# A row laid into PSUM by ScalarE in place of an identity product: the output stage of a graph layer

**Profiler page.** One profiled execution on the slowest core, in us unless ns is written; L12 is line 12 of the kernel. 1 busy time (PEld: TensorE's weight loads), 2 busy tenths in 40 slices (PEclk: granted clock), 3 DMA queues, 4 the chain that ended last, 5 costly groups with the idle time before them and its releaser, 6 DMA issues. The chain is left out here.

```text
span 2215.2 us, 34794 instructions
## 1 busy us (share of the span) xinstructions
PE 1811.0 (82%) x6863; PEld 1123.4 (51%) x6864; DVE 1382.6 (62%) x2648; ACT 1089.6 (49%) x2759; POOL 993.6 (45%) x1104
## 2 busy tenths in 40 slices
PE   7999954888788887887887887888788889945997
PEld 3444423555454554554554554555454548833665
DVE  5755435666766776676676666667666767973111
ACT  3444422555555554554555555555555558962221
POOL 3111243555555555555555555555555504422442
PEclk9999977888988999988888899889899899977999
DMA  7555673666666666666666566666666607961110
GB/s 243 188 187 193 209 218 111 180 183 181 194 170 188 186 190 188 187 180 182 178 188 189 168 184 192 182 175 193 180 186 190 180 26 198 242 182 36 57 57 28
DMA packets 215275, 374.91 MB, mean 169 GB/s; under 512 B 33761, under 2 KB 139466, under 8 KB 215162
## 3 DMA queue, kind: packets, MB, share of 16 engines
q0 software_dynamic: 70592, 232.25, 36.6%
q1 hardware_dynamic: 140522, 139.01, 21.1%
q10 hardware_dynamic: 4080, 2.76, 0.4%
HBM read 311.06 MB, written 63.65 MB: 169 GB/s over the span
## 5 line engine op out<-in xcount | busy, mean ns | idle before, releaser
L967 POOL DMA_INDIRECT arena<-kv_rows,source x816 | 784.7, 962 | 700.2 <-PE PACC L1116 463.6
L1096 PE MATMUL PQ<-block_rows,arena 128*128 x1664 | 579.2, 442 | 99.2 <-DVE arena L1254 38.2
L1017 ACT ACTIVATE block_rows<-PACC x832 | 319.9, 385 | 668.7 <-PE PACC L1116 246.0
L1110 PE MATMUL PACC<-arena 128*128 (+1 forms) x1664 | 626.0, 461 | 19.1 <-DVE PACC L1328 8.0
L1096 PEld LDWEIGHTS PQ<-block_rows,arena 128*128 128x128 f32 x1664 | 336.1, 217 | 184.9 <-issue 129.2
L1268 DVE TENSOR_TENSOR arena<-arena,PSM 128x1056 f32<-128x1056 f32 x208 | 259.2, 1247 | 112.8 <-remote 79.7
L1116 PEld LDWEIGHTS PACC<-arena 1*128 1x128 bf16 x832 | 76.1, 92 | 480.8 <-issue 480.8
L1110 PEld LDWEIGHTS PACC<-arena 128*128 128x128 f32 x1664 | 280.8, 207 | 62.6 <-issue 44.7
L1254 DVE TENSOR_TENSOR arena<-PQ,arena 128x1024 f32<-128x1024 f32 x208 | 254.1, 1222 | 53.0 <-issue 24.6
L1116 PE MATMUL PACC<-arena 1*128 1x1 bf16 x832 | 144.0, 173 | 167.0 <-ACT block_rows L1017 152.7
L520 PE MATMUL PP<-w_project,arena 128*128 128x512 f32 x588 | 264.9, 600 | 3.6 <-DVE arena L682 3.6
(11 more groups left out here) (267 smaller groups left out, 2050.1 us busy)
## 6 DMA issues: line engine op xcount, KB each, us to landing
arena<-rel_rows SPq DMA_DIRECT2D x104, 256.0 KB
arena<-kv_rows,source POOLq DMA_INDIRECT x832
kv_rows<-arena SPq DMA_DIRECT2D x49, 260.0 KB
w_project<-chunk_tables SPq DMA_DIRECT2D x52, 132.0 KB
xn_rows<-arena SPq DMA_DIRECT2D x49, 128.5 KB
xn_rows<-arena SPq DMA_DIRECT2D x49, 128.0 KB, 1.9
mix_v_rows<-arena SPq DMA_DIRECT2D x49, 128.0 KB
mix_k_rows<-arena SPq DMA_DIRECT2D x49, 128.0 KB
```

Of the source, the lines that this page charges most:

```text
L967: nc.gpsimd.indirect_dma_start(out=RING[:, u * GROUP + j, :], out_offset=None, in_=m.kv_d[:, :], in_offset=bass.IndirectOffsetOnAxis(ap=m. ...
L1017: nc.scalar.activation(m.QA[:, ds(w // 4, AW)], PA[:, ds(bank(w % 4), AW)], ACT.Copy).then_inc(shut, 1)
L1096: ins = nc.tensor.matmul(PQ[:, q % 2, j * D:(j + 1) * D], OHT[:, q // 2, 4 * (q % 2) + j, :], m.QA[:, ds(start, D)], start=True, stop=True)
L1110: nc.tensor.matmul(PA[:, ds(bank(v % 4), AW)], OH[:, q // 2, 4 * (q % 2) + j, :], m.arena[:, ds(place + (4 * q + j) * KVW + D, AW)], start ...
```

**Starting point.**

| | before |
|---|---|
| three timed executions | 1881.85, 1885.6 and 3244.26 us, median 1885.6 us |
| span of the profiled execution | 2215.2 us |
| PE, PEld, DVE, ACT, POOL busy over the span | 82%, 51%, 62%, 49%, 45% |
| slices 6 and 7 of 40, PE busy in tenths, PEclk | 5 and 4 tenths, 7 and 7 |
| output phase, first to last of its products | 1831.1 to about 1963 us of the span |

**Reference program.**

```python
xn = _layernorm(x)
# gnn: o = attn_out @ Wo;  y = o + xn;  layernorm(y) * gamma + beta
# mix: out = heads(q, context) @ Wout;  layernorm(out) * gamma
x = x + gnn(xn, ...) + mix(xn, ...)          # called x1 in the kernel
x = x + ffn(_layernorm(x), ...)              # routed rows get y * weight + xn2, the rest xn2
```

**Patch.** The identity product goes. In its place ScalarE copies the normalised row into the PSUM bank (`lay`), and the two Wo products add to it. The two halves get banks of their own: three buffers for the first half (PG) and two for the second (PM), where there were four for both. TensorE opens the three PG banks once, ahead of the loop, with a product of zeros. The base row of the output moves from ScalarE to GpSimd.

```diff
-        PO = ctx.enter_context(nc.psum_tensor("POO", [P, 4, 512], F32))
+        PG = ctx.enter_context(nc.psum_tensor("POG", [P, 3, 512], F32))[:, :, 0:D]
+        PM = ctx.enter_context(nc.psum_tensor("POM", [P, 2, 512], F32))[:, :, 0:D]
...
-                need(sp, o_made, b - 3)
+                need(sp, laid, b - 3)
                 sp.dma_start(NI[:, b % 4, :], m.xn_d[b * P:(b + 1) * P, :]).then_inc(n_in[b % 4], 16)
...
+            def base(b):
+                pool.wait_ge(lined, 2 * b + 2)
+                if b >= 4:
+                    pool.wait_ge(base_out[b % 4], b // 4 * 16)
+                nc.gpsimd.tensor_scalar(BASE[:, b % 4, :], X1(b), LINE[:, b % 4, 1:2], LINE[:, b % 4, 0:1],
+                                        ALU.mult, ALU.add).then_inc(base_made, 1)
...
             def squares(b):
...
-                for k in range(2):
+                for k, half in enumerate((PG[:, b % 3, :], PM[:, b % 2, :])):
...
-            def base(b):
-                act.wait_ge(lined, 2 * b + 2)
-                if b >= 4:
-                    act.wait_ge(base_out[b % 4], b // 4 * 16)
-                nc.scalar.activation(BASE[:, b % 4, :], X1(b), ACT.Identity, scale=LINE[:, b % 4, 1:2],
-                                     bias=LINE[:, b % 4, 0:1]).then_inc(base_made, 1)
+            def lay(b):
+                act.wait_ge(n_in[b % 4], (b // 4 + 1) * 16)
+                need(act, scaled, 2 * (b - 3) + 1)
+                need(act, squared, 2 * (b - 3) + 2)
+                nc.scalar.activation(PG[:, b % 3, :], NI[:, b % 4, :], ACT.Copy).then_inc(laid, 1)
...
             for s in range(NB + 2 * AHEAD):
                 if s < NB:
                     copy(s)
...
                     second(s - 2 * AHEAD)
-                    base(s - 2 * AHEAD)
+                if s + 1 < NB:
+                    lay(s + 1)
...
             def mix(b):
-                need(pe, x1_made, b - 3)
-                need(pe, squared, 2 * (b - 3))
-                pe.wait_ge(n_in[b % 4], (b // 4 + 1) * 16)
-                nc.tensor.matmul(PO[:, b % 4, 0:D], m.ident[:, :], NI[:, b % 4, :], start=True, stop=False)
                 pe.wait_ge(at_copied, b + 1)
+                pe.wait_ge(laid, b + 1)
                 for k in range(2):
-                    nc.tensor.matmul(PO[:, b % 4, 0:D], ATQ[:, b % 3, k * P:(k + 1) * P], m.Wo[:, k, :], start=False, stop=(k == 1))
+                    nc.tensor.matmul(PG[:, b % 3, :], ATQ[:, b % 3, k * P:(k + 1) * P], m.Wo[:, k, :], start=False, stop=False,
+                                     skip_group_check=True)
+                need(pe, x1_made, b - 1)
                 for k in range(2):
-                    ins = nc.tensor.matmul(PO[:, b % 4, D:2 * D], ATQ[:, b % 3, D + k * P:D + (k + 1) * P], m.Wmix[:, k, :],
+                    ins = nc.tensor.matmul(PM[:, b % 2, :], ATQ[:, b % 3, D + k * P:D + (k + 1) * P], m.Wmix[:, k, :],
                                            start=(k == 0), stop=(k == 1))
                 ins.then_inc(o_made, 1)
```

More of the change, by code:

```diff
@@ L1439, in output_phase @@
     LINE = ring(4, 2)
+    BLANK = take(D // 2, BF16)
     AHEAD = 3
@@ L1454, in output_phase @@
         lined, tabled, begun = sem("o_lined"), sem("o_tabled"), sem("o_begun")
+        laid, opened, blanked = sem("o_laid"), sem("o_opened"), sem("o_blanked")
         chain = sem("o_chain")
@@ L1502, in add_x @@
                 nc.gpsimd.tensor_tensor(YX[:, b % 3, :], YG[:, b % 3, :], XB[:, b % 4, :], ALU.add).then_inc(summed, 1)
-            for s in range(NB + 3):
+            def base(b):
[4 more added lines that the diff above has]
+                                        ALU.mult, ALU.add).then_inc(base_made, 1)
+            for s in range(NB + 7):
                 if s == 0:
@@ L1512, in _ @@
                     add_x(s - 3)
+                if 0 <= s - 7 < NB:
+                    base(s - 7)
             for r in range(4):
@@ L1532, in squares @@
                 need(act, inverted, b - 5)
-                for k in range(2):
+                for k, half in enumerate((PG[:, b % 3, :], PM[:, b % 2, :])):
                     need(act, squared, b * 2 + k)
-                    nc.scalar.activation(SQUARE, PO[:, b % 4, k * D:(k + 1) * D], ACT.Square, scale=1.0 / 16,
+                    nc.scalar.activation(SQUARE, half, ACT.Square, scale=1.0 / 16,
                                          accum_out=VAR[:, b % 6, 2 + k:3 + k]).then_inc(squared, 1)
@@ L1549, in second @@
                                      bias=LINE[:, b % 4, 0:1]).then_inc(x2_made, 1)
-            def base(b):
-                act.wait_ge(lined, 2 * b + 2)
-                if b >= 4:
-                    act.wait_ge(base_out[b % 4], b // 4 * 16)
-                nc.scalar.activation(BASE[:, b % 4, :], X1(b), ACT.Identity, scale=LINE[:, b % 4, 1:2],
-                                     bias=LINE[:, b % 4, 0:1]).then_inc(base_made, 1)
+            def lay(b):
[3 more added lines that the diff above has]
+                nc.scalar.activation(PG[:, b % 3, :], NI[:, b % 4, :], ACT.Copy).then_inc(laid, 1)
             nc.scalar.activation(SQUARE[:, 0:1], m.ones[:, 0:1], ACT.Sqrt, bias=m.eps[:, :]).then_inc(begun, 1)
             act.wait_ge(begun, 1)
+            act.wait_ge(opened, 1)
+            lay(0)
             for s in range(NB + 2 * AHEAD):
@@ L1582, in mix @@
             def mix(b):
-                need(pe, x1_made, b - 3)
-                need(pe, squared, 2 * (b - 3))
-                pe.wait_ge(n_in[b % 4], (b // 4 + 1) * 16)
-                nc.tensor.matmul(PO[:, b % 4, 0:D], m.ident[:, :], NI[:, b % 4, :], start=True, stop=False)
                 pe.wait_ge(at_copied, b + 1)
+                pe.wait_ge(laid, b + 1)
                 for k in range(2):
-                    nc.tensor.matmul(PO[:, b % 4, 0:D], ATQ[:, b % 3, k * P:(k + 1) * P], m.Wo[:, k, :], start=False, stop=(k == 1))
+                    nc.tensor.matmul(PG[:, b % 3, :], ATQ[:, b % 3, k * P:(k + 1) * P], m.Wo[:, k, :], start=False, stop=False,
+                                     skip_group_check=True)
+                need(pe, x1_made, b - 1)
                 for k in range(2):
-                    ins = nc.tensor.matmul(PO[:, b % 4, D:2 * D], ATQ[:, b % 3, D + k * P:D + (k + 1) * P], m.Wmix[:, k, :],
+                    ins = nc.tensor.matmul(PM[:, b % 2, :], ATQ[:, b % 3, D + k * P:D + (k + 1) * P], m.Wmix[:, k, :],
                                            start=(k == 0), stop=(k == 1))
                 ins.then_inc(o_made, 1)
+            pe.wait_ge(blanked, 1)
+            for u in range(3):
+                ins = nc.tensor.matmul(PG[:, u, :], BLANK[0:1, 0:P], BLANK[0:1, 0:D],
+                                       start=True, stop=False, skip_group_check=True)
+            ins.then_inc(opened, 1)
             for s in range(NB + 1):
@@ L1602, in _ @@
             t = Tally(dve, chain)
+            nc.vector.memset(BLANK[0:1, :], 0.0).then_inc(blanked, 1)
             def invert(c):
@@ L1611, in scale @@
                 need(dve, summed, b - 2)
-                nc.vector.scalar_tensor_tensor(out=YG[:, b % 3, :], in0=PO[:, b % 4, 0:D], scalar=SD[:, b % 6, 2:3],
+                nc.vector.scalar_tensor_tensor(out=YG[:, b % 3, :], in0=PG[:, b % 3, :], scalar=SD[:, b % 6, 2:3],
                                                in1=m.rows[:, 0, :], op0=ALU.mult, op1=ALU.mult).then_inc(scaled, 1)
-                nc.vector.scalar_tensor_tensor(out=PO[:, b % 4, D:2 * D], in0=PO[:, b % 4, D:2 * D], scalar=SD[:, b % 6, 3:4],
+                nc.vector.scalar_tensor_tensor(out=PM[:, b % 2, :], in0=PM[:, b % 2, :], scalar=SD[:, b % 6, 3:4],
                                                in1=m.rows[:, 2, :], op0=ALU.mult, op1=ALU.mult).then_inc(scaled, 1)
@@ L1634, in first @@
                 dve.wait_ge(scaled, 2 * b + 2)
-                nc.vector.tensor_tensor(X1(b), PO[:, b % 4, D:2 * D], YX[:, b % 3, :], ALU.add).then_inc(x1_made, 1)
+                nc.vector.tensor_tensor(X1(b), PM[:, b % 2, :], YX[:, b % 3, :], ALU.add).then_inc(x1_made, 1)
             def stats(b):
```

**After the run.** Slower: a run takes 7.9% more time than it did.

The kernel after the change takes 2031.4 us (median of four executions, 2027.5 to 2032.1), against 1883.7 us before: 1.079 times as long, with a 95% interval of 1.078 to 1.081. That is 148 us more, where the ring was forecast to add 134 us; the time lies inside the range. The ratio leaves out the one disturbed execution of before, at 3244 us; the profiled execution of after took 2030.9 us and has a span of 2029.2 us.

A forecast was written before the change was run, and what follows sets the result against it. A closed ring of waits was to bound the output phase: 0.69 + 3.35 + 1.03 = 5.07 us, taken as 5.5 us; 48 x (5.5 - 2.71) = 134 us more gives 2020 us, range 1985 to 2065 us.

The forecast's parts named there:

- the ring: Output phase: second product waits for x1 two blocks back, closing a chain passed once per block; adds 134 us.
- The ring's length: Output phase, per block: transposes 0.69 us, copy to end of x1 3.35 us, second product 1.03 us; together 5.07 us.
- the hand-overs: Between engines in the output phase: add a little to 5.07 us, within the 5.5 us taken with the clock.
- The order on VectorE: Output phase: VectorE makes x1 of block b-2 only after scaling block b-1; no separate size given.
- The clock: TensorE, output phase: idle nearly half of each ring, its clock sags; with hand-overs 5.07 us becomes 5.5 us.
- GpSimd has room for the base rows: Output phase: GpSimd, busy 28.9 of 60 us, can take over the base rows.
- Without the ring ScalarE would set about 2.6 us and the time would be about 1880 us: Output phase, if blocks overlap: ScalarE paces at about 2.6 us a block, about 1880 us; within 2% had chance 0.05.
- ScalarE's new row operation: ScalarE, output phase: trades one row operation for another of the same size.

**Why the prediction came out as it did.**

**The main cause.** The forecast was 2020 us, and 2031.4 us were measured, by the mechanism that it named. The change left two PSUM buffers for the second product where there were four. TensorE's second product of a block then waits for x1 of the block before last, VectorE makes that x1 only after scaling the block before, and the scaling comes behind that block's own product, the next transposes and their copy, the squares and the roots. This closed chain, the ring, is passed once in each block. Blocks that followed each other every 2.71 us now do so every 5.73 us, and 48 times the difference is 145 of the 148 us lost (1883.7 to 2031.4 us). A third buffer for that product, its bank taken from the transposes and all the rest of the change kept, brought the kernel to 1896.8 us; the one wait alone, put into the kernel before, took it to 2006.2 us.

**The ring's length: right.** The forecast added 0.69 us of transposes, 3.35 us from the copy to the end of x1 and 1.03 us of product to 5.07 us. With the clock at its upper level a turn measured 5.04 us, so the hand-overs that the forecast would add on top added nothing.

**The order on VectorE: right.** The forecast said that x1 stands behind the scaling of the next block. With only that order turned round and still two buffers the kernel took 1896.7 us.

**The clock: right in kind, too small.** The forecast took 5.5 us a block, 0.43 us over the ring, since TensorE would idle nearly half of each turn. Four useless products per block in TensorE's wait put the granted clock from a mean of 0.72 back at 1.00, and the time at 1993.2 us, 38 us less; a mean turn fell from 5.73 to 4.91 us, so the lower clock cost 0.82 us a block, about twice what was allowed. Luck hid some 8 us of this miss, 48 x (5.07 - 4.91): the first three turns are shorter, while the pipeline fills, which the forecast left out. Together, 48 x (5.73 - 5.5) is 11 of the 14 us between the 134 us forecast and the 148 us measured. The result also suggests that taking the identity product off TensorE made matters worse inside a ring: the kernel before with the wait added still had that product, ran at a clock of 0.84 and turned in 5.22 us; but the two kernels differ in more than that. The Trainium skill, in the page "TensorE: Matmul & The Clock Gate", Part 1, says that a gate sets the array's clock by how busy TensorE has recently been. The runs agree: with the useless products the clock rose from 0.72 to 1.00.

**"GpSimd has room for the base rows": wrong as reasoned.** By busy time there was room, 28.9 of 60 us. But the base row stands ahead of GpSimd's attention row, which in the trace begins where the base row ends, 10 to 20 ns ahead of VectorE's weighing (each new row times the router's weights, summed), and beside it the weighing went from 0.414 to 0.887 us. In the measured result this cost nothing that the trace shows, as VectorE waited 138 us for the roots in any case. With a third buffer and the row laid later it made VectorE work without a gap, 2.95 us a block, and with VectorE's order turned round as well TensorE waited for GpSimd instead.

**"Without the ring ScalarE would set about 2.6 us and the time would be about 1880 us": wrong in what sets the pace.** ScalarE's new row operation is not of the same size as the old one, as the forecast had it: the laying takes 0.39 us where the base row took 0.59 us. Yet with the third buffer the blocks came every 3.02 us. A second ring, missed in the forecast, runs from laying a row to the scaling that frees its bank; with the row laid later the time fell only from 1896.8 to 1893.0 us. With a third buffer, later laying and the new order on VectorE it was 1883.0 us at 2.72 us a block, near the 1880 us named but no faster than the kernel before. So the rest of the change held no gain in any order that was run; the pace passed to the ring of ScalarE's laying, to VectorE, and then, as the trace reads, to a ring through GpSimd's base row and attention row that takes 5.55 us for two blocks.

**What to carry to other kernels.**

Where a change lowers a buffer count, write down what the producer now waits for, and follow that instruction back through each engine's program order: if the way leads to the producer's own last output, the sum of that way is the pace, whatever the busy shares say. Busy time says whether work fits on an engine; it does not say what the work will be next to, or behind. And a waiting TensorE can pay twice, as here, where the wait was worth 112 us and the clock 38 us.

**What the runs showed of the hardware.**

VectorE's weighing, which reads two SBUF operands, took 0.414 us in the kernel before and 0.887 us in the kernel after, where GpSimd's attention row, an operation of 0.62 us, began beside it. In the same trace, once the last attention row had passed (1765.92 us), the weighing took 0.41 to 0.50 us (from 1770.97 us on), with base rows still being made. In the changed kernel with VectorE's order turned round the weighing took 0.414 us again, and GpSimd's base row beside it went from 0.557 to 0.827 us. That the weighing is what lengthens the base row shows at the start of that run's phase, where the first base row has no weighing beside it and the second has one:

```profile
1517.32 0.56 POOL L1511 TENSOR_SCALAR arena<-block_rows,arena 128x256 f32<-128x256 f32 x1
...
1517.38 0.41 DVE L1654 TENSOR_TENSOR block_rows<-POM,arena 128x256 f32<-128x256 f32 x1
...
1520.36 0.81 POOL L1511 TENSOR_SCALAR arena<-block_rows,arena 128x256 f32<-128x256 f32 x1
...
1520.43 0.39 DVE L1648 SCALAR_TENSOR_TENSOR arena<-arena,row_vectors 128x256 f32<-128x256 f32 x1
```

Beside x1, which reads one operand from PSUM, the base row takes 0.56 us; beside the weighing it takes 0.81 us. One of the two is held up, then, and the change of order moved the cost, from 0.47 us a block on VectorE to 0.27 us on GpSimd. The Trainium skill's page "SBUF — State Buffer", section "Who interferes with whom", says that a VectorE instruction with two SBUF inputs contends with a GpSimd instruction that reads SBUF. The trace agrees, by these numbers. The same section says that the order of issue decides which of them blocks. The starts in the traces do not settle this: the weighing that took 0.887 us is shown 10 to 20 ns behind the attention row and the base row that took 0.827 us is shown 70 ns ahead of the weighing, but the first weighing of the kernel after, 10 ns behind the attention row as well (1534.36 us), took 0.39 us and the attention row 0.88 us. The trace places GpSimd's spans only roughly.
